# Second attention layer: TensorE's step in halves, with half of the values between the two score halves

**Profile.** The page is one execution under the profiler, slowest core; times in us unless marked ns, Lnnn a source line. Parts: engine busy times, 40 slices in busy tenths (PEclk is TensorE's granted clock), DMA queues, the critical chain, the costliest instruction groups (busy, mean ns, idle before and its releaser), DMA issues.

```text
span 2342.5 us, 63251 instructions
## 1 busy us (share of the span) xinstructions
PE 1973.9 (84%) x28767; PEld 1096.4 (47%) x28767; DVE 1880.9 (80%) x1967; ACT 1611.5 (69%) x1610; POOL 44.8 (2%) x25
## 2 busy tenths in 40 slices
PE   1567777777557599999999999999999999999986
PEld 0221111111134356666666666666666666666664
DVE  6875655555478788898999899899899899889975
ACT  2324444444424388888888888888888888889980
POOL 0300000000210000000000000000000000000000
PEclk9755655566779799999999999999999999999997
DMA  4000000000101000000000000000000000000000
GB/s 141 0 0 0 1 1 1 1 0 1 61 10 48 2 2 2 3 2 3 2 3 2 3 2 2 2 2 2 3 3 3 2 2 3 2 3 2 3 2 9
DMA packets 8436, 19.77 MB, mean 8 GB/s; under 512 B 1250, under 2 KB 5892, under 8 KB 7916
## 3 DMA queue, kind: packets, MB, share of 16 engines
q1 hardware_dynamic: 7480, 11.53, 1.7%
q10 hardware_dynamic: 692, 4.24, 0.5%
HBM read 15.24 MB, written 0.52 MB: 7 GB/s over the span
## 4 chain that ended last, share of the span: by engine, by line
PE 53%; ACT 20%; DVE 18%; issue 7%; DMA 1%; DVEq 1%; SPq 0%; ACTq 0%
PE S L1141 17%; PE A L929 7%; ACT probs L766 6%; ACT arena L766 6%; DVE probs L1369 5%; PE A L1158 4%; PE A L882 4%; PE A L1162 4%; PE A L1160 4%; ACT arena L764 3%; ACT arena L769 2%; PE S L916 2%; DVE xhat L1685 2%; PE A L800 1%; PE A L1075 1%
## 5 line engine op out<-in xcount | busy, mean ns | idle before, releaser
L1141 PE MATMUL S<-arena 64*128 64x512 f16 x4896 | 633.1, 378 | 50.0 <-ACT arena L766 13.8
L1682 DVE SCALAR_TENSOR_TENSOR arena<-arena 128x2048 f16<-128x2048 f32 x204 | 467.5, 2292 | 95.1 <-ACT arena L769 95.1
L1158 PEld LDWEIGHTS A<-arena 128*128 128x128 bf16 x4896 | 444.8, 98 | 98.6 <-issue 70.2
L1158 PE MATMUL A<-arena 128*128 128x65 f16 x4896 | 478.5, 193 | 6.0 <-DVE xhat L1685 4.6
L1160 PE MATMUL A<-arena 128*128 128x64 f16 x4896 | 476.7, 192 | 0.0
L1160 PEld LDWEIGHTS A<-arena 128*128 128x128 bf16 x4896 | 447.6, 98 | 5.9
L764 ACT ACTIVATE arena<-S 128x1024 f32<-128x1024 f32 x408 | 396.1, 1024 | 25.5 <-PE S L1141 15.1
L769 ACT ACTIVATE arena<-arena 128x2048 f32<-128x2048 f32 x204 | 390.2, 1913 | 6.5
L1369 DVE TENSOR_REDUCE probs<-A 128x1 f32<-128x416 f32 (+1 forms) x344 | 259.9, 798 | 152.3 <-PE A L882 142.6
L619 ACT ACTIVATE arena<-S 128x1024 f32<-128x1024 f32 x208 | 200.1, 1022 | 227.5 <-PE S L916 227.5
L1141 PEld LDWEIGHTS S<-arena 64*128 64x128 f16 x4896 | 190.7, 94 | 327.0 <-ACT probs L766 74.3
(11 more groups left out here) (232 smaller groups left out, 2511.1 us busy)
## 6 DMA issues: line engine op xcount, KB each, us to landing
arena<-in_ctx_t ACTq DMA_DIRECT2D x1, 3328.0 KB, 15.8
arena<-in_ew SPq DMA_DIRECT2D x16, 193.0 KB, 2.4
arena<-in_w SPq DMA_DIRECT2D x1, 2560.0 KB, 10.0
probs<-in_w ACTq DMA_DIRECT2D x1, 576.0 KB, 4.3
xres<-in_x SPq DMA_DIRECT2D x1, 512.0 KB, 5.9
arena<-in_wo SPq DMA_DIRECT2D x1, 512.0 KB, 4.1
arena<-in_we SPq DMA_DIRECT2D x1, 512.0 KB, 4.4
out_x<-xres SPq DMA_DIRECT2D x1, 512.0 KB, 3.2
```

Source lines behind the costliest of these rows:

```text
L1141: last = nc.tensor.matmul(S4[:, 2 * half + a, :], k[rows, keys], q[rows, p % 2, n], start=(i == 0), stop=(i == 2))
L1158: nc.tensor.matmul(o, p_hi, v1[:, t, a, D1:VW], start=(t == 0 and q % 3 == 0 and a == 0), stop=False, skip_group_check=True)
L1682: nc.vector.scalar_tensor_tensor(out=plow1[g % 2], in0=w, scalar=EXP_LO, in1=hi, op0=ALU.max, op1=ALU.subtract).then_inc(low_done, 1)
```

**Timings so far.**

| what | value |
|---|---|
| time, median of 3 runs | 2328.1 us (2326.04 to 2337.32) |
| the profiled execution | 2344.26 us, span 2342.5 us |
| TensorE matmul busy | 1973.9 us (84%), 28767 instructions |
| VectorE busy | 1880.9 us (80%) |
| ScalarE busy | 1611.5 us (69%) |

**Computes.**

```python
lat = layernorm(latents, ln_l_w, ln_l_b)
ctx = layernorm(context, ln_c_w, ln_c_b)
q = (lat @ Wq).reshape(b, n, H, D).transpose(0, 2, 1, 3)
kv = ctx @ Wkv
k, v = jnp.split(kv, 2, axis=-1)
...
attn = jnp.einsum('bhnd,bhsd->bhns', q, k) * D ** (-0.5)
attn = jnp.clip(attn, -11.0, 11.0)
attn = jax.nn.softmax(attn, axis=-1)
out = jnp.einsum('bhns,bhsd->bhnd', attn, v)
out = out.transpose(0, 2, 1, 3).reshape(b, n, INNER)
return out @ Wo + bo
```

**Patch.**

`scores1` and `pv1` now do one half each (512 queries; query tiles 0 to 3 or 4 to 7), and the loop runs: score half 0 of g+2, projection slots of g, values of g for half 0, score half 1 of g+2, values of g for half 1. The waits of each half and the counts of the semaphores stay; `pair_pv` is raised behind the second half of the values. The number of matmuls and their shapes stay.

```diff
--- before.py
+++ after.py
@@ -1123,32 +1123,31 @@
                                         x_lo[:, n])
                 end.then_inc(proj_psum, 1)
 
-            def scores1(g):
+            def scores1(g, half):
 
                 p, t = divmod(g, KT)
-                if t == 0:
+                if t == 0 and half == 0:
                     pe.wait_ge(proj_done, slot_of["q", p, 1] + 1)
-                if t % 4 == 0:
+                if t % 4 == 0 and half == 0:
                     pe.wait_ge(proj_done, slot_of["k", p, t // 4] + 1)
                 keys = slice(P * t, P * (t + 1))
-                for half in range(2):
-                    if g:
-                        pe.wait_ge(s_read, 2 * g + half - 1)
-                    n = slice(half * 512, half * 512 + 512)
-                    for i, (k, q) in enumerate(((k1_hi, q1_hi), (k1_hi, q1_lo), (k1_lo, q1_hi))):
-                        for a in range(2):
-                            rows = slice(D1 * a, D1 * (a + 1))
-                            last = nc.tensor.matmul(S4[:, 2 * half + a, :], k[rows, keys], q[rows, p % 2, n],
-                                                    start=(i == 0), stop=(i == 2))
-                    last.then_inc(scored, 1)
-
-            def pv1(g):
+                if g:
+                    pe.wait_ge(s_read, 2 * g + half - 1)
+                n = slice(half * 512, half * 512 + 512)
+                for i, (k, q) in enumerate(((k1_hi, q1_hi), (k1_hi, q1_lo), (k1_lo, q1_hi))):
+                    for a in range(2):
+                        rows = slice(D1 * a, D1 * (a + 1))
+                        last = nc.tensor.matmul(S4[:, 2 * half + a, :], k[rows, keys], q[rows, p % 2, n],
+                                                start=(i == 0), stop=(i == 2))
+                last.then_inc(scored, 1)
+
+            def pv1(g, half):
 
                 p, t = divmod(g, KT)
                 if t % 4 == 0:
                     pe.wait_ge(proj_done, slot_of["v", p, t // 4] + 1)
                 pe.wait_ge(low_done, g + 1)
-                for q in range(QT):
+                for q in range(4 * half, 4 * half + 4):
                     if t == 0 and p and q % 3 == 0:
                         pe.wait_ge(acc_read, 3 * (p - 1) + q // 3 + 1)
                     for a in range(2):
@@ -1161,22 +1160,27 @@
                                          skip_group_check=True)
                         last = nc.tensor.matmul(o, plow1[g % 2][:, at:at + P], v1[:, t, a, D1:VW], start=False,
                                                 stop=(t == KT - 1), skip_group_check=True)
-                last.then_inc(pair_pv, 1)
+                if half == 1:
+                    last.then_inc(pair_pv, 1)
 
             for n in slots_at["early"]:
                 if n >= 4:
                     pe.wait_ge(proj_done, n - 3)
                 project1(n, n % 4)
             pe.wait_ge(proj_done, len(slots_at["early"]))
-            scores1(0)
-            scores1(1)
+            for g in range(2):
+                for half in range(2):
+                    scores1(g, half)
             for g in range(GROUPS):
                 if g + 2 < GROUPS:
-                    scores1(g + 2)
+                    scores1(g + 2, 0)
                 for n in slots_at.get(g, ()):
                     pe.wait_ge(proj_done, n)
                     project1(n)
-                pv1(g)
+                pv1(g, 0)
+                if g + 2 < GROUPS:
+                    scores1(g + 2, 1)
+                pv1(g, 1)
 
             pe.wait_ge(acc_read, 3 * PAIRS)
             for c in range(8):
```

**After the run.** The kernel now needs 2.3% more time.

The changed kernel took 2388.4 us (median of 4 runs, 2378.8 to 2395.0) beside 2332.7 us of the kernel before on the same chip (4 runs, 2326.0 to 2344.4): 1.023 times the time, 95% interval 1.0171 to 1.029. It is slower by some 54 us by this ratio and lies above the range of the prediction.

What follows compares the result with a forecast made beforehand. TensorE was taken to bound the second attention layer; extra changes of kind (0.42 us a pair) less idle time won (0.28) gave +29 us, or +10 where waits hide restarts; with +16 taken, 2344 us, likely 2308 to 2375.

Steps and rivals of the forecast that it cites:

- the sum: Second attention layer: 0.42 - 0.28 = +0.14 us a pair, times 204 = +29 us; +10 if waits hide restarts; +16 taken.
- The term for changes of kind: TensorE, second attention: one more change each way between score and value matmuls per step, 0.21 us a step, 0.42 a pair.
- The idle time to be won: TensorE idle before the Relu step's second score half, waiting for ScalarE: 3.9%, 0.28 us a pair, winnable by better order.
- The second limit: Loop from Relu step's second Exp through VectorE's pass, half the values, score half, next Relu: 6.9 to 7.0 us a pair.
- The way to the other side: If changes of kind cost nothing where TensorE doesn't starve, the loop sets the pace, 0.15 us a pair below before: 2297 us.

**Why the prediction was wrong: the loop behind the new order was seen, sized too short, and left out of the sum.**

The prediction said 2344 us, slower by 0.5%, from a price for changes of kind on TensorE less the idle time that the new order would win back. Measured were 2388 us, slower by 2.3%. In what follows a pair is an Exp step and the Relu step behind it, a regular pair has one projection slot for keys or values, and "double slots" are the pairs in which a slot for the queries is added, and the one behind each.

**The main cause.** The new order puts score half 1 of step g+2 behind half of the values of step g, and these wait for VectorE's low part of g. In the Relu steps that closes a loop: Relu 1.03 us, second Exp 1.92, low part 2.30, start and half of the values about 1.0, score half 0.77, then the next Relu, 7.12 us in the trace of the changed kernel for two steps. In the pairs without slots this floor is what one sees: they took 6.19 us before and 7.12 after. With the second Exp cut to half of its columns, and TensorE's instructions and their order untouched, the same kernel took 2337.4 us, as much as the kernel before (ratio 0.9998, 0.9975 to 1.0021). So waits that a shorter Exp takes away make 51 us (54 by the profiled executions), and without them the changed kernel is level with the kernel before. About 12 of the 54 fall at double slots, where the slots wait for VectorE rather than in the loop; some 40 are left for the order of score half and values, an estimate. That run also spares ScalarE some 0.9 us a pair, but ScalarE isn't the tight engine (345 of 400 us busy in the changed kernel, 319 in that run); the kernel before was not run with the shorter Exp, so what it would have gained is not shown. A second run agrees in direction: with the halves of the values taken one half later, so that the score half stands behind values of step g-1, the kernel took 2366 us (1.0125 times before), and without slots 6.55 instead of 7.12 us a pair. It gained only some 22 us, as its order brought waits of its own at double slots (8.12 against 7.78 us a pair). And with score half 1 behind all of the values, where the loop is 7.8 us long, it took 2511 us in one run, though that order adds no change of kind.

**The term for changes of kind was right.** A change of kind is one between score matmuls on 64 rows and value matmuls on 128. The prediction put the two extra ones of a step at 0.21 us. In the changed kernel a step of scores and values takes 3.18 us where it took 2.96, and two small 64-row matmuls put among the values, in the order of before, took 0.26 us where the pace is 0.03, and made the kernel slower by 1.7%; twins of them on 128 rows took 0.09 us and made it slower by 0.3%. The Trainium skill has a rule for this, on its page "TensorEngine Tiling (Array Packing)", section Tiling Modes, Key Properties: changing the tiling mode drains TensorE. These traces agree that such a change costs time: the first 64-row matmul starts 0.13 us behind the last 128-row one, 0.10 above the pace, and both extra changes of a step together cost 0.17 to 0.22 us. A drain as such they don't show.

**The idle time to be won was sized too small.** The prediction took 0.28 us a pair from the busy share. TensorE's own work for a regular pair is best seen where it hardly waits: 7.01 us with the changed order and the short Exp. Less the four extra changes (0.42) that makes 6.59 us for the order of before, whose pairs took 7.07: 0.48 us were idle. The busy rows hide a part: a value matmul is shown with 0.19 to 0.21 us where starts are 0.03 apart, so the last one ahead of a pause covers much of it. A run in which only the slots were moved between the score halves shows what was there: 2294.9 us, ratio 0.982 (0.9783 to 0.9856), 6.80 us a regular pair. Its order has two extra changes of kind a regular pair, 0.21 us, which again leaves 6.59.

**The second limit was named and then not used.** The prediction estimated this loop at 6.9 to 7.0 us a pair and let it say only that the waits "may not all go". This is the step that failed, and two things were wrong in it. The size: a half of the values takes 1.02 us from the end of VectorE's low part to its own end, where it takes 0.83 us in a running stream; the loop is 7.12 us without slots, and where it meets VectorE's other passes regular pairs take 7.15. And the place: the limit holds for every pair of steps, with or without slots. The last pair of heads has no slots, and its 24 pairs took 6.19 us before. A floor of 7.12 there is +0.93 us each, 22 us, of which 0.3 us each would be changes of kind; the sum had multiplied one mean for regular pairs by 204. Another 14 us were lost at the seven boundaries between pairs of heads (7.14 to 7.48 us), where the chain of the changed kernel runs through VectorE's clamp, low part and output pass to the values, and from there to the score half. With the short Exp these boundaries took 7.20 us.

**The account.** Moving the slots alone: -1.8% (2335.8 to 2294.9 us, -41). Splitting the values with a score half between, at TensorE's own price: +1.8% (to 2337.4, +42; from 6.80 to 7.01 us a regular pair, the price of two changes of kind). The waits that the new order then meets, the loop above all: +2.3% (to 2388.4, +51). The first two are what the forecast weighed against each other, and they came out even; the third decided. The last share rests on the run with the short Exp alone. Its 12 us at double slots belong to the slots' waits for VectorE, and the 2388.4 us were measured on another chip than the other three times (before: 2332.7 there, 2335.8 here), which leaves it uncertain by some 3 us.

**The way to the other side** was given as 2297 us, if changes of kind cost nothing and the loop set a pace below today's. That took the loop for 0.15 us a pair shorter than the regular pairs of before (7.06). It was 7.12 us. One change of kind lies in the loop; without its 0.1 us it would be 7.0, hardly below the regular pairs of before and 0.8 us above those without slots. So this way was closed whatever the changes of kind had cost, as an estimate from these rows; no run takes them away.

**What to carry to other kernels.**

When instructions of an in-order queue are interleaved more finely, write down for each piece what it now stands behind, and add up the loop that this closes through the other engines, with the price of a restart after a wait; compare this floor with the period of every stretch, also of those with less work, and not only with the mean. Here half a step of look-ahead was given away to win back idle time put at 0.3 us a pair. A change in parts should be tried in parts: moving the slot ahead of the second score half was worth 1.8%, and the split of the values took all of it and 2.3% more. And what an engine gets for idle time is better read from a run in which it never waits than from its busy share (0.48 us a pair here against 0.28).

**What the runs showed of the hardware that was not expected.**

The change between 64-row and 128-row matmuls costs a lot beside matmuls of 65 columns: the pair of 64-row matmuls of 64 columns took 0.26 us in a stream that moves at 0.03 us a matmul, as long as eight value matmuls, where the same pair on 128 rows took 0.09. Going from a projection slot's 128-row matmuls to the values' 128-row matmuls shows no such gap: the first value matmul ends 0.03 us after the last of the slot in the chain of the changed kernel (1658.41 to 1658.44 us). And a stage can be at once busier and slower on its tightest engine: TensorE went from 384.4 to 392.1 us of 400 with 2% fewer matmuls done.
